# V's C12 split second, G's sums read from its banks, the first loads by quarters, and eleven products of zeros at the start

**Profile.** One profiled execution on the slowest core, in us unless ns is written; L12 is line 12 of the kernel. 1 busy time (PEld: TensorE's weight loads), 2 busy tenths in 40 slices (PEclk: granted clock), 3 DMA queues, 4 the chain that ended last, 5 costly groups with the idle time before them and its releaser, 6 DMA issues.

```text
span 560.2 us, 10942 instructions
## 1 busy us (share of the span) xinstructions
PE 524.3 (94%) x3816; PEld 498.3 (89%) x3816; DVE 361.4 (65%) x718; ACT 329.4 (59%) x783; POOL 282.5 (50%) x212
## 2 busy tenths in 40 slices
PE   5995999999999999999999999999999999999994
PEld 4784999999989999998999999899999989999993
DVE  3796565767576576757557675756766575676665
ACT  4652556655655665575566657556665755656453
POOL 0497437447283744727384472738456273844002
PEclk9996999999999999999999999999999999999999
DMA  8304234250523425051332506133250514304011
GB/s 290 160 0 182 82 113 151 73 191 2 189 75 115 149 75 187 0 192 70 125 137 75 187 0 195 67 138 124 75 187 0 203 59 155 107 0 150 2 76 75
DMA packets 23635, 62.12 MB, mean 111 GB/s; under 512 B 1216, under 2 KB 1216, under 8 KB 21696
## 3 DMA queue, kind: packets, MB, share of 16 engines
q1 hardware_dynamic: 23616, 61.87, 31.1%
HBM read 45.09 MB, written 16.78 MB: 110 GB/s over the span
## 4 chain that ended last, share of the span: by engine, by line
PE 78%; DVE 9%; issue 5%; ACT 4%; DMA 2%; SPq 1%; ACTq 0%; POOLq 0%; POOL 0%; DVEq 0%
PE chain L227 10%; PE chain L229 9%; PE chain L228 9%; PE s_bank L227 6%; PE s_bank L228 6%; PE s_bank L229 6%; PE o_bank L227 5%; PE o_bank L228 5%; PE o_bank L229 5%; PE bank_y L228 4%; PE bank_y L229 4%; PE bank_y L227 4%; DVE v_lo L656 3%; ACT v_hi L511 2%; DMA parts<-in_wk_t 2%
## 5 line engine op out<-in xcount | busy, mean ns | idle before, releaser
L892 POOL TENSOR_TENSOR s_lo<-xs,s_hi 128x512 fp32r<-128x512 f32 x60 | 89.9, 1527 | 102.0 <-ACT s_hi L471 102.0
L478 ACT COPY parts<-chain 128x256 f32<-128x256 f32 x180 | 66.9, 372 | 90.2 <-PE chain L229 89.2
L886 POOL TENSOR_TENSOR a_lo<-xt,a_hi 128x512 fp32r<-128x512 f32 x60 | 78.4, 1326 | 56.5 <-ACT a_hi L464 56.5
L227 PE MATMUL s_bank<-t_hi,a_hi 128*128 128x256 f32 x256 | 73.8, 288 | 6.8 <-DVE t_lo L656 6.8
L531 ACT ACTIVATE squares<-xn,neg_mean 128x512 f32<-128x512 f32 x64 | 46.3, 724 | 50.8 <-DVE neg_mean L723 45.1
L228 PE MATMUL s_bank<-t_lo,a_hi 128*128 128x256 f32 x256 | 73.7, 288 | 0.0
L229 PE MATMUL s_bank<-t_hi,a_lo 128*128 128x256 f32 x256 | 73.6, 288 | 0.0
L656 DVE TENSOR_TENSOR v_lo<-parts,v_hi 128x512 fp32r<-128x512 f32 x45 | 49.9, 1111 | 15.7 <-ACT v_hi L511 15.5
L227 PEld LDWEIGHTS s_bank<-t_hi,a_hi 128*128 128x128 f32 x256 | 50.3, 196 | 7.8 <-DVE t_lo L656 7.2
L716 DVE SCALAR_TENSOR_TENSOR xn<-o_bank,xn 128x512 f32<-128x512 f32 x64 | 44.0, 687 | 19.8 <-PE o_bank L229 19.7
L708 DVE SCALAR_TENSOR_TENSOR p_lo<-soft,inv_sum,p_hi 128x256 fp32r<-128x256 f32 x64 | 42.0, 661 | 21.3 <-ACT p_hi L521 21.3
(11 more groups left out here) (173 smaller groups left out, 1741.3 us busy)
## 6 DMA issues: line engine op xcount, KB each, us to landing
xn<-in_x SPq DMA_DIRECT2D x16, 1024.0 KB, 5.3
xt<-in_x_t SPq DMA_DIRECT2D x15, 1024.0 KB, 4.8
out<-xn SPq DMA_DIRECT2D x15, 1024.0 KB, 4.2
adj<-in_adj_t SPq DMA_DIRECT2D x16, 512.0 KB, 3.3
xt<-in_x_t SPq DMA_DIRECT2D x4, 256.0 KB, 4.9
xn<-in_w SPq DMA_DIRECT2D x4, 256.0 KB, 5.0
xn<-in_wq_t SPq DMA_DIRECT2D x1, 1024.0 KB, 8.7
parts<-in_wk_t SPq DMA_DIRECT2D x1, 1024.0 KB, 10.7
```

What stands on the lines that cost most here:

```text
L227: nc.tensor.matmul(dst, a[0], b[0], start=first, stop=False, skip_group_check=shared)
L478: nc.scalar.copy(dst[:, c], src[:, c]).then_inc(copied, 1)
L886: nc.gpsimd.tensor_tensor(a_lo[:, slot, a], xt[:, a], a_hi[:, slot, a].bitcast(F32), ALU.subtract).then_inc(a_lo_ready, 1)
L892: nc.gpsimd.tensor_tensor(s_lo[:, s], xs[:, s], s_hi[:, s].bitcast(F32), ALU.subtract).then_inc(s_lo_ready, 1)
```

**Timings so far.**

- time, median of 3 runs (range): 561.83 us (561.16 to 562.45)
- the profiled execution: its own time, its span: 561.95 us, 560.2 us
- busy: PE, PEld, DVE, ACT, POOL: 524.3, 498.3, 361.4, 329.4, 282.5 us
- granted TensorE clock, mean over the span: 0.988
- 40 to 45 us: PE busy, DVE busy: 3.14 of 5, 5.00 of 5
- 45 to 50 us: PE busy, DVE busy, granted clock: 0.03 of 5, 5.00 of 5, 0.54
- 50 to 55 us: PE busy, matmuls, granted clock: 5.00 of 5, 23, 0.50
- wk's load, issue to landing: 10.7 us

**Task.**

```python
def gnn(feature, graph, weight, wq, wk):
    output = jnp.einsum('bni,io->bno', feature, weight)
    q = jnp.einsum('bni,io->bno', feature, wq)
    k = jnp.einsum('bni,io->bno', feature, wk)
    alpha = jnp.einsum('bno,bmo->bnm', q, k)
    alpha = jnp.maximum(alpha, 0.0) * (graph != 0).astype(alpha.dtype)
    alpha = jax.nn.softmax(alpha, axis=1)
    return jnp.einsum('bnm,bmo->bno', alpha, output)

# x: (32, 256, 512) f32, adj: (32, 256, 256) int32, the weights 512 x 512
x = _layernorm(x + gnn(x, adj, weight, wq, wk), axis=-1)   # (x - mean) / sqrt(var + 1e-5)
```

**Change tried.** C12 of V is split ahead of C11 on ACT and DVE, and the next T waits for two of V's low parts, not three; the order of C21's sum moves with it. In the last pair, the four splits of p move in between the splits of V. G's blocks are split and summed with one operand read from the PSUM banks; of G only B12 is still copied to SBUF, and the sums come in halves. x of pair 0, wq and wk are loaded, split and waited for by quarters (k). Eleven products of zeros stand ahead of the first V, and GpSimd splits x and xs of pair 1 before the sums of w.

```diff
--- before
+++ after
@@ -103,13 +103,18 @@
...
         wk_raw = parts[:, 0:4].rearrange("q k j n -> q k (j n)")
-        g_raw = wk_raw
         wq_hi, wq_lo = t_hi, t_lo
...
+        b12 = parts[:, 0]
...
+        def quarter(x, k):
+            return x[:, k // 2::2, k % 2]
...
@@ (semaphores: one of wq and wk for each quarter; zeros_ready and b12_copied are new, g_copied goes)
@@ -190,11 +197,13 @@
...
             x0 = x_t[0].rearrange("q (u k n) -> q u k n", u=4, k=2)
-            for k, u in enumerate(A_ORDER):
-                sp.dma_start(xt[:, u], x0[:, u]).then_inc(x0_loaded[k], 16)
+            for k in range(K):
...
+                sp.dma_start(quarter(xt, k), quarter(x0, k)).then_inc(x0_loaded[k], 16)
                 sp.dma_start(w_raw[:, k], w_rows[:, k]).then_inc(w_loaded[k], 16)
-            sp.dma_start(wq_raw, wq_rows).then_inc(wq_loaded, 16)
-            sp.dma_start(wk_raw, wk_rows).then_inc(wk_loaded, 16)
+            for k in range(K):
+                sp.dma_start(wq_raw[:, k], wq_rows[:, k]).then_inc(wq_loaded[k], 16)
+                sp.dma_start(wk_raw[:, k], wk_rows[:, k]).then_inc(wk_loaded[k], 16)
             load_xt(1, second=True)
...
@@ -283,7 +292,7 @@
...
-                    pe.wait_ge(v_lo_ready, 4 * p - 1)
+                    pe.wait_ge(v_lo_ready, 4 * p - 2)
                 t_half(P1, 0, slot, chain_t)
...
@@ -348,14 +357,14 @@
...
                 for k in range(K):
+                    pe.wait_ge(a_hi_ready, k + 1)
                     pe.wait_ge(w_hi_ready, k + 1)
                     for r in range(R - 1):
-                        pe.wait_ge(a_hi_ready, 2 * (k // 2) + r // M + 1)
                         left, right = v0_parts(r, k)
                         nc.tensor.matmul(ring[r], left[0], right[0], start=(k == 0), stop=False)
+                    pe.wait_ge(a_lo_ready, k + 1)
                     pe.wait_ge(w_lo_ready, k + 1)
                     for r in range(R - 1):
-                        pe.wait_ge(a_lo_ready, 2 * (k // 2) + r // M + 1)
                         left, right = v0_parts(r, k)
...
@@ -364,6 +373,7 @@
...
+                pe.wait_ge(gt_summed, 8)
                 for k in range(K):
...
@@ -441,6 +451,10 @@
...
+            pe.wait_ge(zeros_ready, 1)
+            for _ in range(11):
+                nc.tensor.matmul(o_bank[1][:], s_hi[:, 0, 0, 0:P], s_hi[:, 0], start=True, stop=True)
             fill_first_v()
...
@@ -564,13 +578,19 @@
...
                     split_s(p + 1, S2)
+                else:
+                    split_p(p, 0)
+                    split_p(p, 1)
...
                     split_s(p + 1, S1)
+                else:
+                    split_p(p, 2)
+                    split_p(p, 3)
+                split_v(p, A12)
                 split_v(p, A11)
-                split_v(p, A12)
                 if more:
...
@@ -585,15 +605,15 @@
...
                     nc.scalar.mul(p_hi[:, j], g_bank[j][:, 1], -1.0).then_inc(g_hi_ready, 1)
+                    if j == 0:
+                        act.wait_ge(qk_lo_ready, 2 * K)
+                    nc.scalar.mul(b12[:, j], g_bank[j][:, 1], -1.0).then_inc(b12_copied, 1)
                 else:
...
                     nc.scalar.mul(g_hi[:, b:b + 2, j - 2], g_bank[j][:], -1.0).then_inc(g_hi_ready, 1)
-                if j == 0:
-                    act.wait_ge(qk_lo_ready, 2 * K)
-                nc.scalar.mul(g_raw[:, j], g_bank[j][:].rearrange("q j n -> q (j n)"), -1.0).then_inc(g_copied, 1)
...
             def split_gt(b):
-                act.wait_ge(gt_summed, b - T1 + 1)
+                act.wait_ge(gt_summed, 2 * (b - T1) + 2)
                 nc.scalar.copy(g_hi[:, G_PLACE[b]], g_sum(b)).then_inc(gt_hi_ready, 1)
...
@@ -604,16 +624,16 @@
...
-            for k, u in enumerate(A_ORDER):
+            for k in range(K):
                 act.wait_ge(x0_loaded[k], 16)
-                nc.scalar.copy(a_hi[:, 0, u], xt[:, u]).then_inc(a_hi_ready, 1)
+                nc.scalar.copy(quarter(a_hi[:, 0], k), quarter(xt, k)).then_inc(a_hi_ready, 1)
                 act.wait_ge(w_loaded[k], 16)
...
                                w_raw[:, k].rearrange("q (j n) -> q j n", j=2)).then_inc(w_hi_ready, 1)
-            act.wait_ge(wq_loaded, 16)
-            act.wait_ge(wk_loaded, 16)
             for k in range(K):
+                act.wait_ge(wq_loaded[k], 16)
+                act.wait_ge(wk_loaded[k], 16)
                 nc.scalar.copy(wq_hi[:, k], wq_raw[:, k].rearrange("q (j n) -> q j n", j=2)).then_inc(qk_hi_ready, 1)
...
@@ -631,14 +651,13 @@
...
                 split_first_t(j)
+            split_first_v(R - 1)
             for b in W_ORDER:
                 split_wt(b)
-            split_first_v(R - 1)
             for r in range(R):
...
-            act.wait_ge(gt_summed, 4)
-            act.wait_ge(g_lo_ready, 6)
+            act.wait_ge(gt_summed, 8)
             step(1, 1, first=True)
...
@@ -646,8 +665,6 @@
...
             for r in range(R):
-                split_p(PAIRS - 1, r)
-            for r in range(R):
                 centred_squares(PAIRS - 1, 1, r, by_tile=True)
...
@@ -671,15 +688,15 @@
...
-            AT = {A22: 1, A11: 2, A12: 3, A21: 4}
+            T_AT, V_AT = {A22: 1, A11: 2, A12: 3, A21: 4}, {A22: 1, A12: 2, A11: 3, A21: 4}
...
             def split_t(p, u):
-                dve.wait_ge(t_hi_ready, 4 * p + AT[u])
+                dve.wait_ge(t_hi_ready, 4 * p + T_AT[u])
                 whole = {A22: c22, A11: c11, A12: chain_t, A21: c21}[u]
...
             def split_v(p, u):
-                dve.wait_ge(v_hi_ready, 4 * p + AT[u])
+                dve.wait_ge(v_hi_ready, 4 * p + V_AT[u])
                 whole = {A22: c22, A11: c11, A12: chain_v, A21: c21}[u]
...
@@ -733,13 +750,15 @@
...
-            def step(p, slot, turn):
+            def step(p, slot, turn, more=True):
                 before = turn if slot == 1 else turn - 1
...
+                dve.wait_ge(v_lo_ready, 4 * p)
                 sum_c11(m)
...
@@ -764,10 +783,16 @@
...
                 sum_c11(m)
+                if not more:
+                    split_p(p, 0)
+                    split_p(p, 1)
                 split_v(p, A22)
-                split_v(p, A11)
                 split_v(p, A12)
                 sum_c21(m)
+                split_v(p, A11)
+                if not more:
+                    split_p(p, 2)
+                    split_p(p, 3)
                 split_v(p, A21)
...
@@ -775,19 +800,34 @@
...
             def split_g(j):
+                def rest_of(dst, rows, hi):
+                    nc.vector.scalar_tensor_tensor(out=dst, in0=rows, scalar=-1.0, in1=hi.bitcast(F32), op0=ALU.mult,
+                                                   op1=ALU.subtract).then_inc(g_lo_ready, 1)
...
                 dve.wait_ge(g_hi_ready, (2, 4, 5, 6)[j])
-                dve.wait_ge(g_copied, j + 1)
-                rows = g_raw[:, j].rearrange("q (j n) -> q j n", j=2)
                 if j < 2:
...
+                    dve.wait_ge(b12_copied, j + 1)
                     b = G_PLACE[B11]
-                    rest(g_lo[:, b, j], rows[:, 0], g_hi[:, b, j]).then_inc(g_lo_ready, 1)
-                    rest(p_lo[:, j], rows[:, 1], p_hi[:, j]).then_inc(g_lo_ready, 1)
+                    rest_of(g_lo[:, b, j], g_bank[j][:, 0], g_hi[:, b, j])
+                    rest_of(p_lo[:, j], g_bank[j][:, 1], p_hi[:, j])
                 else:
                     b = G_PLACE[B21]
-                    rest(g_lo[:, b:b + 2, j - 2], rows, g_hi[:, b:b + 2, j - 2]).then_inc(g_lo_ready, 1)
...
-            def sum_gt(b, left, right):
-                nc.vector.tensor_tensor(g_sum(b), left, right, ALU.subtract).then_inc(gt_summed, 1)
+                    rest_of(g_lo[:, b:b + 2, j - 2], g_bank[j][:], g_hi[:, b:b + 2, j - 2])
...
+            def sum_gt(b, k):
...
+                dst = g_sum(b)[:, k]
+                if b == T1:
+                    dve.wait_ge(b12_copied, k + 1)
+                    nc.vector.tensor_tensor(dst, g_bank[k][:, 0], b12[:, k], ALU.add).then_inc(gt_summed, 1)
+                else:
...
+                    if b != T3:
+                        dve.wait_ge(gt_summed, (1 if b == T2 else 3) + k)
+                    block, less = {T2: (1, g_sum(T1)), T3: (1, b12), D4: (0, g_sum(T2))}[b]
+                    nc.vector.scalar_tensor_tensor(out=dst, in0=g_bank[2 + k][:, block], scalar=-1.0, in1=less[:, k],
+                                                   op0=ALU.mult, op1=ALU.subtract).then_inc(gt_summed, 1)
...
@@ -797,9 +837,10 @@
...
-            for k, u in enumerate(A_ORDER):
+            nc.vector.memset(s_hi[:, 0].bitcast(F32), 0.0).then_inc(zeros_ready, 1)
+            for k in range(K):
                 dve.wait_ge(a_hi_ready, k + 1)
-                rest(a_lo[:, 0, u], xt[:, u], a_hi[:, 0, u]).then_inc(a_lo_ready, 1)
+                rest(quarter(a_lo[:, 0], k), quarter(xt, k), quarter(a_hi[:, 0], k)).then_inc(a_lo_ready, 1)
                 dve.wait_ge(w_hi_ready, k + 1)
...
```

(32 more changed lines are left out.)

**Effect.** Change in run time: -4.6%.

| | before | after |
|---|---|---|
| time, median of 4 runs (range) | 561.86 us (561.16 to 562.45) | 536.25 us (535.95 to 536.5) |
| ratio to before, 95% interval | | 0.9544 (0.9528 to 0.9561) |
| span of the profiled execution | 560.2 us | 534.7 us |
| granted TensorE clock over the span | 0.988 | 0.999 |

The kernel is 25.6 us faster, 4.6%. The page after has PE busy for 98% of the span, and 95% of the chain of work that ended last is PE's; before it was 78%.

A forecast was written before the change was run, and what follows sets the result against it. The prediction took PE to be held up at three stretches: V to the next T 11.5 us, the start 11.5, the end 1.5. Together 24.5 us: 561.8 becomes 537.3, stated as 538, range 532 to 546.

The forecast's parts named there:

- V's order: Between V's end and the next T: C12's split, coming second, ends about 1.3 us earlier; 11.5 of 12.7 us go.
- the 1.2 us kept back: Between V and the next T: the part of the 12.7 us wait not counted as gained; 11.5 us was expected.
- G on VectorE: At the start: G's splits and sums, 16 us before, take 7 us when read from PSUM banks.
- Loads and zeros: At the start: quarters of wq and wk and the zeros let G end about 3.5 us earlier.
- The half clock: At S of pair 0: after only a short gap, the half clock at 50 to 55 us, worth 2.2 us, stays away.
- The end: Ahead of the last O: two p splits leave the 3.0 us wait, gaining 1.5 us.
- The strongest way to the other side: Waits reappear at A11's split or bank_y's sum, late GpSimd W sums delay exponents and pair 1's V: 564 us; slower 0.03.

The follow-up runs named there:

- the second batch: Kernel before with GpSimd held until the last split of G's sums, 559.24 us, run beside the unchanged kernel before, 562.71 us.

**Why the prediction came out: 538 us forecast, 536.25 measured.**

The main cause of the outcome, 25.6 us less, is that PE waits less for VectorE at three places: 12.2 to 12.7 us between V and the next T, 6.0 us ahead of S of pair 0 with 1.9 us of half clock behind it, and 1.4 us ahead of the last O. The other 3.4 us are PE's own earlier end of the work ahead of that S, by the loads and the clock at the start.

- **V's order.** The prediction said that of the 12.7 us that PE waits for V's low parts, 11.5 would go, because C12's split, the last of three that T waits for, would come 1.3 us earlier when 0.9 was waited each time. The mechanism was right; the 1.2 us kept back was the term that was mis-sized, as 12.2 went by the one and 12.7 by the other trace. C12's split ends 1.45 us earlier, C21's sum 1.4 us earlier, and no wait came back. The kernel before with this part alone took 551.6 us (562.1 before), its 14 waits gone, and 12.2 us fewer between the first S and the last V. The margin is about 0.5 us, by an estimate: 1.45 us earlier where 0.9 was waited. V's splits that read both operands from SBUF (C22, C11, C21) went from 1.11 to 1.36 us on average, but T waits for only one of them now, the first.
- **G on VectorE.** The prediction held that VectorE was slow because its operands came from SBUF while GpSimd worked, and that G read from the PSUM banks would take 7 us in place of 16. Right: the operations take 0.4 to 0.7 us each and 6 us together, with idle time of VectorE between them, as PE's next product of G was not yet there. With G put back into SBUF the new kernel takes 542.2 us, 6.0 more. The cause itself was shown with the old kernel: with GpSimd held back, the very same instructions took 0.41 us in place of 1.51 and 0.69 in place of 1.78; S of pair 0 started at 42.7 us in place of 50.0. The Trainium skill states it in "SBUF — State Buffer", section "Who interferes with whom": a VectorE instruction with two inputs in SBUF contends with a GpSimd instruction that reads SBUF, and one with at most one SBUF input, outside the two-port performance modes, does not. The traces agree, with those numbers; and in the new kernel six of G's operations took 0.42 us each from a PSUM bank while GpSimd ran its sums of x (18.5 to 23.7 us).
- **Loads and zeros.** The prediction said that G would end about 3.5 us earlier by the quarters and the zeros, and S of pair 0 start near 40.5 us. Right in size: G ended 3.4 us earlier (29.4 to 26.0 us), and S started at 40.58 us. It did not divide the 3.5 us between the two. With wq and wk loaded whole the new kernel takes 541.5 us, 5.3 more; its first product of G starts 4.0 us later, and the clock fell in the gap before it. Without the zeros the traces differ by 0.8 us and the times by 1.55 us (537.8), with overlapping intervals. So in the new kernel the quarters of wq and wk matter, the zeros little. The 5.3 us is not what the quarters add to the old kernel, whose first product of G, with whole loads, came 0.8 us earlier (18.37 us) than that of the new kernel with whole loads (19.15). What x of pair 0 by quarters is worth was not run alone.
- **The half clock.** The prediction said that a short gap would not bring the half clock back, worth 2.2 us. Right: the gap was 0.8 us, the clock stayed at 2.4 GHz, and the waits apart the stretch from S of pair 0 to the last V was 1.9 us shorter. With G in SBUF the gap was 4.4 us, and the granted clock behind it 0.52 in 45 to 50 us.
- **The end.** 1.5 us forecast for taking two splits of p out of the last wait, 1.4 measured (3.0 to 1.6 us). This was read from the traces; it was not run alone. With V's order alone the wait stayed 3.0 us, and it stayed 1.6 us in the new kernel with G, the whole loads or no zeros put back; that leaves the moved splits of p.
- **The strongest way to the other side**, new waits at bank_y or A11 and a late GpSimd, did not occur. It came close: GpSimd's sums of w ran until 44.5 us, and ScalarE went straight from the last split of w to the exponents of pair 0 at 45.1 us.

Put back one at a time, G in SBUF, whole loads and no zeros cost 6.0, 5.3 and 0.8 to 1.55 us, 12.1 to 12.9 together, while the start gained 9.4 + 1.9 = 11.3. They do not simply add: G in SBUF and whole loads each also left a gap (4.4 and 4.7 us) behind which the granted clock fell (0.52 and 0.75 over the 5 us behind it).

**What to carry to other kernels.**

When VectorE and GpSimd work at the same time, look at the same form of instruction in both company and solitude before counting operations. If it is over twice as slow, read one operand from the PSUM bank where it still stands, or move GpSimd's work, before making the work smaller. Where an engine waits a little at each step, order its helpers' work by what releases it, and leave the slow operations that nobody waits for behind that. A long wait in front of PE can cost clock as well as its length, so removing one can pay more than its row in the list of waits: behind 6.8 us came some 2 us of half clock, behind the 14 waits of 0.9 us none.

**What the runs showed of the hardware that was not expected.**

- VectorE became busier and the kernel faster: 361 us busy before, 387 after, and 395 with V's order alone, for the same splits of V and p. V's splits from SBUF went from 1111 to 1355 ns on average, those of p from 661 to 950. Rows of the page before and after (busy us, mean ns, then the idle time before them):

```profile
L656 DVE TENSOR_TENSOR v_lo<-parts,v_hi 128x512 fp32r<-128x512 f32 x45 | 49.9, 1111 | 15.7 <-ACT v_hi L511 15.5
L708 DVE SCALAR_TENSOR_TENSOR p_lo<-soft,inv_sum,p_hi 128x256 fp32r<-128x256 f32 x64 | 42.0, 661 | 21.3 <-ACT p_hi L521 21.3
...
L673 DVE TENSOR_TENSOR v_lo<-parts,v_hi 128x512 fp32r<-128x512 f32 x45 | 59.9, 1355 | 2.7 <-ACT v_hi L525 2.7
L725 DVE SCALAR_TENSOR_TENSOR p_lo<-soft,inv_sum,p_hi 128x256 fp32r<-128x256 f32 x64 | 59.6, 950 | 2.4 <-ACT p_hi L535 2.4
```

  Busy and idle together hardly moved: 65.6 and 62.6 us for V's splits, 63.3 and 62.0 for p's. What was idle time ahead of a split is now time within it, so the higher busy share cost PE nothing. That a split now starts sooner and then waits for GpSimd is the likely reading; no run tested it.

- The burden falls on VectorE far more than on GpSimd: at the start of the kernel before, VectorE's splits went from 0.69 to 1.7 us, while GpSimd's operations of the same size took 1.3 us with VectorE idle and 1.3 to 1.7 us beside it.
- A gap of about 2 us ahead of G was followed by a granted clock of 0.72 in one execution, while 1.35 us in another was not. Nor does the length alone decide: the wait of 3.0 us ahead of the last O was followed by a clock of 1.00 in the kernel before and of 0.82 with V's order alone. The same kernel's clock over the span differs from run to run (0.980 to 0.991 for the kernel before in the second batch), so a change that leaves a gap of such a length may gain another amount in each run.
